# One program instead of three, with the first expert tiles loaded and turned inside the attention's last image

## The chip, the cores and the metric

The kernel runs on one core of a Trainium2 chip. Its engines are TensorE (PE), VectorE (DVE), ScalarE (ACT), GpSimd (POOL) and SyncE (SP, which here only issues transfers). The metric is the device time of one launch in microseconds. Inputs and output lie in the chip's memory.

## What is computed

64 images of 12 channels and 224 x 224 pixels are pooled in patches of 16 x 16 and embedded, 196 tokens of 192 numbers each. One transformer layer follows: attention with random features, and a layer of eight experts of which each token uses its two best.

```python
pooled = x.reshape(B, C, n, K, n, K).sum(axis=(3, 5))
h = einsum('bcij,ce->bije', pooled, channel_weights).reshape(B, n * n, 192)
h = h + attention(layernorm(h))
#   q1 = exp(q_dash - diag - max over features) + eps, k1 = exp(k_dash - diag - one max) + eps
#   out = q1 (k1' v) / (q1 sum(k1)) @ W_proj + b_proj, 12 heads of 16, 44 features
h = h + experts(layernorm(h))
#   top 2 of 8 by x @ Wg, softmax of the two scores as weights
#   y_e = gelu(x @ W1[e] + b1[e]) @ W2[e] + b2[e], 192 -> 384 -> 192
```

## The kernel before

The work has four stages. The pooling (to about 400 us) streams the 154 MB of pixels. The attention goes image by image, 98 tokens in each of two halves, with the result of an image in h2, two rows of tokens per image (h2v). As soon as rows are ready and gated, GpSimd scatters them by expert to the memory region slots_d (`scatter`, one indirect DMA for each of the two chosen experts). The expert stage takes 57 tiles of up to 512 rows from slots_d: 48 of 512 rows and 9 of 256. The last stage reads the two results of each token from y_d, adds them to h2, and writes the output.

The expert stage, tile by tile:
- SP: `place` reads the tile's row and expert from the table `where`, `load_x` loads 512 rows into xin (2 buffers), `load_w1` three pieces of W1 into w1t, `load_w2` b1, W2 and b2. x of tile n+2 waits for ypr_done, W1 for w1_lo, W2 for ys_b of tile n.
- DVE: `centred` applies the layer norm's mean and scale (L1829, four blocks of 128 rows), `turned` makes the low part of the turned x (L1839) and the small columns of weights and destinations, `weight_low` the low part of W1 (L1855, L1857), `results` adds the bias (L1869). `statistics` (L1249) takes the norm statistics of an image.
- PE: `turn` transposes x in p_kd (L1692, L1694), `hidden` is 15 matmuls (L1710 to L1714) of high and low parts into p_qk, p_m, p_qd, `output` 12 matmuls, 6 in a small tile, (L1723) into p_qt.
- ACT: `highs` casts the turned x into its high part (L1777 to L1780), `weight_high` that of W1 (L1787), `tile` is the Gelu (L1766), `weighted` the scaling by the gate (L1758).
- POOL: `send` writes finished rows to y_d by indirect DMA (L1929), between them the scatters of the last images (L477).

In the attention, `turn_rows` (PE, L1493) transposes the attended values of an image into p_kd beside the key features, `turned` (ACT, L1007) copies them to ats, `project` (PE, L1545 and L1547) writes p_m, `rows` (ACT, L1013) copies p_m to h2. p_kd and p_m are also the targets of the expert stage's `turn` and `hidden`.

Of the kernel before, what the change touches and what calls it, by code (L numbers as in the profile page):

```python
# [19 lines left out]
ALU = mybir.AluOpType  # L20
ACT = mybir.ActivationFunctionType
AX = mybir.AxisListType
F32 = mybir.dt.float32
# [9 lines left out]
NT = 2 * B  # L33
# [70 lines left out]
def vit_block(nc, x, cw, w_qkv, w_proj, b_proj, proj, wg, w1, b1, w2, b2, out):  # L104
    with ExitStack() as ctx:
# [128 lines left out]
        fill, end = carve(end, 128, [FSL, SQ, ROW], of=us32)  # L234
        assert end <= T // 2
        xin, end = carve(0, 128, [2, SQ, ROW])
        b1t, end = carve(end, 128, [2, 3])
        b2t, end = carve(end, 128, [2, D])
        hid, end = carve(end, 128, [3, ST])
# [405 lines left out]

        with nc.Block() as block:  # L646

            @block.sync
            def _(sp):
# [38 lines left out]
                for s in range(PSL):  # L688
                    sp.wait_ge(pad_out[s], 16 * SPARE // PSL)

            @block.gpsimd
            def _(pool):
# [148 lines left out]
                pool.wait_ge(tables, 7)  # L841
                for b in range(GB - 2, B):
# [19 lines left out]
                    for n in rows[1:]:  # L862
                        if n % GT == 0:
                            pool.wait_ge(gate_d, GSTEPS * (n // GT + 1))
                        scatter(pool, n)

            @block.scalar
            def _(act):
# [200 lines left out]
                image(B - 1, 1, more=False)  # L1069
                act.wait_ge(kd_ready, 2 * B + 2)  # L1070
                turned(B - 1, 1)
                rows(B - 1)

            @block.vector
            def _(dve):

# [222 lines left out]
                image(B - 1, 1, more=False)  # L1299
                statistics(B - 1)  # L1300

            @block.tensor
            def _(pe):

# [308 lines left out]
                pe.wait_ge(h2_done, B - 1)  # L1613
                project(B - 1, 1)

        with nc.Block() as block:  # L1617

            @block.sync
            def _(sp):  # L1620
                def place(n):

                    return (sp.value_load(where[0:1, bass.ds(n, 1)], min_val=0, max_val=XROWS - ST),
                            sp.value_load(where[0:1, bass.ds(n + TILES, 1)], min_val=0, max_val=NE - 1))

                def load_x(row, s, nq=SQ):

                    sp.dma_start(xin[:, s, 0:nq, :], slots_d[bass.ds(row, 128 * nq), :].rearrange("(p q) n -> p q n", q=nq))\
                      .then_inc(x_ld[s], 16)

                def load_w1(e, s):
                    rows = w1[bass.ds(e, 1)].rearrange("a k n -> (a k) n")
                    sp.dma_start(w1t[:, s, 0:HID], rows[0:128, :]).then_inc(w1_ld[s], 16)
                    for half in range(2):
                        sp.dma_start(w1t[DB * half:DB * half + DB, s, HID:2 * HID], rows[128:D, :]).then_inc(w1_ld[s], 16)

                def load_w2(e, s):
                    sp.dma_start(b1t[:, s, :], b1[bass.ds(e, 1)].rearrange("a (m p) -> (a p) m", p=128),
                                 allow_slow_non_contiguous=True).then_inc(w2_ld[s], 16)
                    sp.dma_start(w2t[:, s, :, :], w2[bass.ds(e, 1)].rearrange("a (m p) n -> (a p) m n", p=128))\  # L1640
                      .then_inc(w2_ld[s], 16)
                    sp.dma_start(b2t[:, s, :], b2[bass.ds(e, 1)].to_broadcast([128, D]))\
                      .then_inc(w2_ld[s], 16)

                for s in range(2):
                    row, e = place(s)
                    load_x(row, s)
                    load_w1(e, s)
                    load_w2(e, s)
                def tiles(first, last):  # L1650
                    with sp.Fori(first // 2, last // 2) as i:
                        for s in range(2):
                            row, e = place(2 * i + s)

                            sp.wait_ge(ypr_done, 4 * i + 2 * s - 2)
                            sp.sem_inc(begun, 1)
                            load_x(row, s)
                            sp.wait_ge(w1_lo, 4 * i + 2 * s - 2)
                            sp.sem_inc(begun, 1)
                            load_w1(e, s)  # L1660

                            sp.wait_ge(ys_b, 2 * i + s - 1)
                            sp.sem_inc(begun, 1)
                            load_w2(e, s)

                tiles(2, EARLY)
                sp.wait_ge(tab_d, TABLED[1])
                for s in range(XSL):
                    sp.wait_ge(hb_out[s], 32 * (NT // XSL))
                for s in range(FSL):  # L1670
                    sp.wait_ge(fill_out[s], 16 * NE // FSL)
                tiles(EARLY, ETILES)
                sp.wait_ge(tab_d, TABLED[2])
                for n in range(ETILES, TILES):
                    row, e = place(n)
                    sp.wait_ge(ypr_done, 2 * n - 2)
                    load_x(row, n % 2, blocks(n))
                    sp.wait_ge(w1_lo, 2 * n - 2)
                    load_w1(e, n % 2)
                    sp.wait_ge(ys_b, n - 1)  # L1680
                    load_w2(e, n % 2)
# [349 lines left out]
```

## Time and profile before

| | us |
|---|---|
| median of 3 runs | 1595.42 (1593.99 to 1595.90) |
| profiled execution, time | 1596.2 |
| its span | 1594.4 |
| TensorE busy | 1134.7 |
| VectorE busy | 1138.5 |
| ScalarE busy | 795.1 |
| GpSimd busy | 639.6 |

The span goes from the first to the last instruction of the profiled execution; 1.8 us of its time lie around it. Busy times are sums over stages with different limits, so none of them is a bound by itself. Every row of the trace is one instruction or several like ones; the square bracket at its end says how long the engine sat idle before it and which event ended the idle time. A q behind an engine's name (SPq, POOLq) marks the engine's sequencer: waits, branches and issues of transfers.

### The profile page before, as it was taken

What the parts mean: (1) busy time and instruction counts of PE and PEld (TensorE: products, weight loads), DVE (VectorE), ACT (ScalarE), POOL (GpSimd) and SP (SyncE); (2) the same over time, 40 slices, a digit from 0 to 9 for tenths busy, and PEclk for the clock granted to TensorE, in tenths of its full rate; (3) what the DMA queues carried; (4) which work ended last, traced back from release to release, by engine and by line L of the source; (5) the groups of instructions that cost most, each with busy time, mean ns of one, the idle gap of its engine ahead of it and who ended that gap; (6) DMA issues with size and microseconds to landing.
All of it is one profiled execution on the core that took longest, in us unless ns stands there. A gap on an engine that the chain in (4) does not pass through costs nothing. (4 is left out here: it accounts for less than half of the span.)

```text
span 1594.4 us, 27588 instructions
## 1 busy us (share of the span) xinstructions
PE 1134.7 (71%) x7812; PEld 926.7 (58%) x7812; DVE 1138.5 (71%) x2559; ACT 795.1 (50%) x2218; POOL 639.6 (40%) x677
## 2 busy tenths in 40 slices
PE   0303234254779999999999998599999999998300
PEld 0203123042458777878778776488888888887300
DVE  5685988989657878788787886377665655655276
ACT  1423323233136666666666665366666666665200
POOL 6000000000013257777777777265676544443100
PEclk9999999999999999999999999799999999999755
DMA  9999999998000111111111111466777665666398
GB/s 378 426 425 375 406 398 424 368 421 302 4 1 2 53 59 39 42 39 39 41 37 42 39 39 49 119 194 194 235 224 218 190 191 180 189 176 191 109 352 328
DMA packets 145346, 300.50 MB, mean 188 GB/s; under 512 B 53377, under 2 KB 112723, under 8 KB 134515
## 3 DMA queue, kind: packets, MB, share of 16 engines
q1 hardware_dynamic: 101404, 243.82, 42.8%
q0 software_dynamic: 22608, 41.29, 7.8%
q10 hardware_dynamic: 21255, 14.48, 2.9%
q8 instruction: 33, 0.54, 0.1%
q14 instruction: 46, 0.38, 0.1%
HBM read 241.65 MB, written 57.50 MB: 188 GB/s over the span
## 5 line engine op out<-in xcount | busy, mean ns | idle before, releaser
L1083 DVE TENSOR_REDUCE h<-h 128x14 f32<-128x3584 f32 x63 | 244.5, 3881 | 74.6 <-DMA h<-in_x_dram 74.6
L1929 POOL DMA_INDIRECT y_d<-work x210 | 205.0, 976 | 224.5 <-ACT work L1758 175.9
L477 POOL DMA_INDIRECT slots_d<-h,work x256 | 251.8, 984 | 68.2 <-issue 63.1
L887 ACT ACTIVATE h<-h 128x256 f32<-128x256 f32 x294 | 117.5, 400 | 230.0 <-DMA h<-in_x_dram 132.4
L1723 PE MATMUL p_qt<-us,work 128*128 128x192 f32 x1260 | 218.3, 329 | 15.9 <-issue 15.8
L1723 PEld LDWEIGHTS p_qt<-us,work 128*128 128x128 f32 x1260 | 203.2, 190 | 29.4 <-issue 29.4
L819 POOL TENSOR_TENSOR work<-work 98x528 f32<-98x528 f32 x128 | 136.3, 1065 | 144.9 <-ACT work L989 87.4
L1839 DVE TENSOR_TENSOR xtr<-p_kd,xtr 128x512 fp32r<-128x512 f32 (+1 forms) x114 | 68.2, 640 | 116.3 <-ACT xtr L1777 116.0
L1535 PE MATMUL p_qt<-kuw,work 128*98 128x104 f32 x1536 | 149.6, 255 | 1.2 <-ACT work L999 1.2
L1535 PEld LDWEIGHTS p_qt<-kuw,work 128*98 128x98 f32 x1536 | 147.5, 167 | 2.8 <-ACT kuw L972 1.3
L1766 ACT ACTIVATE work<-p_qk,work 128x512 f32<-128x512 f32 (+1 forms) x57 | 37.5, 657 | 156.0 <-PE p_qk L1714 153.6
L999 ACT ACTIVATE work<-p_qt 88x392 f32<-88x392 f32 x192 | 90.5, 487 | 11.0 <-PE p_qt L1502 10.5
L984 ACT ACTIVATE work<-p_kd,kmx 98x528 f32<-98x528 f32 x128 | 89.5, 700 | 0.0
L1222 DVE TENSOR_REDUCE qm<-p_qd 98x12 f32<-98x528 f32 x128 | 89.3, 698 | 0.2 <-PE p_qd L1484 0.2
L1217 DVE TENSOR_REDUCE ss<-work 98x24 f32<-98x384 f32 x128 | 70.5, 550 | 24.1 <-ACT work L980 23.3
L786 POOL COPY work<-work 98x384 bf16<-98x384 bf16 (+1 forms) x5 | 3.7, 736 | 206.6 <-DVE work L1169 206.6
L1414 PE MATMUL p_qd<-w,us 128*112 128x264 bf16 x112 | 38.2, 444 | 66.2 <-DVE h L1183 66.2
L1019 ACT CAST us<-p_qd 36x196 f32 (+1 forms) x64 | 20.1, 314 | 121.3 <-PE p_qd L1555 121.3
L1758 ACT ACTIVATE work<-work 128x192 f32<-128x192 f32 x210 | 78.3, 445 | 3.0 <-DVE work L1869 3.0
L1829 DVE TENSOR_SCALAR work<-work 128x192 f32<-128x192 f32 x210 | 67.3, 382 | 16.9 <-DMA work<-slots_d 16.9
L638 POOL DMA_DIRECT2D work<-pooled_d x4 | 2.7, 674 | 185.0 <-DMA pooled_d<-h 142.8
L1370 PE MATMUL p_qk<-h,work 12*98 12x12 f32 x192 | 33.9, 316 | 59.3 <-DMA work<-pooled_d 59.3
(287 smaller groups left out, 2843.4 us busy)
## 6 DMA issues: line engine op xcount, KB each, us to landing
h<-in_x_dram SPq DMA_DIRECT2D x84, 1792.0 KB, 13.1
work<-slots_d SPq DMA_DIRECT2D x48, 400.0 KB, 3.7
work<-y_d SPq DMA_DIRECT2D x64, 294.0 KB
us<-in_L_ffn_W_dram SPq DMA_DIRECT2D x57, 288.0 KB
us<-in_L_ffn_W_dram SPq DMA_DIRECT2D x57, 192.0 KB
us<-in_L_ffn_W_dram SPq DMA_DIRECT2D x114, 96.0 KB
out_dram<-work ACTq DMA_DIRECT2D x32, 294.0 KB
work<-in_L_ffn_b_dram SPq DMA_DIRECT2D x57, 96.0 KB
```

The source lines that it names most:

```text
L477: pool.indirect_dma_start(out=slots_d[:, :], out_offset=bass.IndirectOffsetOnAxis(ap=hbi[:, k, n:n + 1], axis=0), in_=h2v[:, n, :], in_off ...
L819: pool.tensor_tensor(e, e, d.unsqueeze(3).to_broadcast([HT, 2, NH // 2, M]), ALU.mult)\
L887: op = act.activation(part[:, j], part[:, j], ACT.Copy, accum_out=strips[:, r % RING, 3, j:j + 1])
L984: act.activation(ek[:, s, t, :, 0:HALF], p_kd[0:HT, :, 0:HALF], ACT.Exp, bias=kmx[0:HT, 2:3]).then_inc(ek_done, 1)
L999: act.activation(eqt[0:PM, s, 2 * r:2 * r + 2, :], p_qt[0:PM, r % 2, 0:2 * TOK].rearrange("p (a t) -> p a t", a=2), ACT.Exp).then_inc(eq_d ...
L1083: dve.tensor_reduce(strips[:, r % RING, s, :], xt[:, s, :].rearrange("p (k j l) -> p j k l", k=PATCH, l=PATCH), AX.XY, ALU.add).then_inc(p ...
L1217: dve.tensor_reduce(ss[:, s, t, :], sq[:, t, :].rearrange("p (h d) -> p h d", d=HD), AX.X, ALU.add)\
L1222: dve.tensor_reduce(qm[:, s, t, :].rearrange("p (g h) -> p g h", g=2), p_qd[0:HT, :, 0:HALF].rearrange("p g (h m) -> p g h m", m=M), AX.X, ...
L1535: mm = pe.matmul(p_qt[0:HT, 1, col:col + WIN], eqt[:, s, p, HT * t:HT * t + HT], kuw[:, s, at0:at0 + WIN], start=(p == 0), stop=(p == PAIR ...
L1723: mm = pe.matmul(p_qt[:, q // 2, D * (q % 2):D * (q % 2) + D], hid[:, m, 128 * q:128 * q + 128], w2t[:, s, m, :], start=(m == 0), stop=(m ...
L1758: act.activation(ys[:, s, q, :], ys[:, s, q, :], ACT.Copy, scale=ypr[:, s, q, 1:2])\
L1929: pool.indirect_dma_start(out=y_d[:, :], out_offset=bass.IndirectOffsetOnAxis(ap=ydst[:, s, q:q + 1], axis=0), in_=ys[:, s, q, :], in_offs ...
```

## The change

The three programs become one. Each engine's code of the second and third program follows its code of the first without a barrier, and three waits take the barrier's part. SP's loads from y_d wait for ys_out of both buffers, that is for the landing of all writes to y_d. PE's first `hidden` waits for h2_done of the last image, whose rows still lie in p_m. POOL's memset of `fill` waits for att_ps of the last image.

The buffers are laid out anew: xin, b1t, b2t and hid move into us32 (the feature columns of the images, dead behind their image; all that is loaded early fits in the columns of the first 60 images), and fill takes their place in work. POOL's memset of a blank part of xtr goes into the attention, behind the memset of pad at image 6.

In SP's stream the first two tiles' loads stand behind the last row load of the attention:

```diff
+                sp.wait_ge(tab_d, TABLED[0])
+                sp.wait_ge(g_ps, B - 3)
+                firsts = [place(s) for s in range(2)]
+                for s in range(2):
+                    load_w1(firsts[s][1], s)
+                for s in range(XSL):
+                    sp.wait_ge(hb_out[s], 32 * (GT * (NG - 2) // XSL))
+                for s in range(2):
+                    load_x(firsts[s][0], s)
+                for s in range(2):
+                    load_w2(firsts[s][1], s)
-                for s in range(2):
-                    row, e = place(s)
-                    load_x(row, s)
-                    load_w1(e, s)
-                    load_w2(e, s)
...
+                for n in range(TILES, TILES + 2):
+                    sp.wait_ge(ys_out[n % 2], landed(n, n // 2))
                 for s in range(YSL):
                     load(s, s)
```

g_ps counts the projected images, hb_out the landed scatters; the first 28 tiles (EARLY) only hold rows of the first 96 token rows. On the other engines the seam reads:

```diff
 # ACT
                 image(B - 1, 1, more=False)
+                weight_high(0, 0, 0, first=True)
                 act.wait_ge(kd_ready, 2 * B + 2)
                 turned(B - 1, 1)
+                highs(0, first=True)
                 rows(B - 1)
-                weight_high(0, 0, 0, first=True)
-                highs(0, first=True)
                 tile(0, 0, 0, first=True)
 # DVE
                 image(B - 1, 1, more=False)
+                centred(0, 0, 0)
+                weight_low(0, 0)
+                centred(1, 0, 1)
                 statistics(B - 1)
-                centred(0, 0, 0)
-                weight_low(0, 0)
-                centred(1, 0, 1)
                 turned(0, 0, first=True)
 # PE
                 turn_rows(B - 1, 1).then_inc(kd_ready, 1)
-                pe.wait_ge(h2_done, B - 1)
-                project(B - 1, 1)
+                pe.wait_ge(ats_done, B)
                 turn(0, 0, 0, first=True)
+                pe.wait_ge(h2_done, B - 1)
+                project(B - 1, 1)
                 hidden(0, first=True)
 # POOL, behind the last scatter of the attention
+                pool.wait_ge(att_ps, B)
                 pool.memset(fill[:, :, :, :], 0.0).then_inc(tables, 1)
```

TensorE's stream from the last image's turned rows to the first hidden matmul, before:

```order
L1493 MATMUL p_kd<-ident,work 72x98 [waits at_done,ats_done]
L1493 MATMUL p_kd<-ident,work 72x98 x3
L1545 MATMUL p_m<-wvp,ats 98x200 [waits pl_in1,ats_done,h2_done]
L1547 MATMUL p_m<-wvp,ats 98x200
L1545 MATMUL p_m<-wvp,ats 98x200
L1547 MATMUL p_m<-wvp,ats 98x200
L646 UNCONDITIONAL_BRANCH
L1683 UNCONDITIONAL_BRANCH [waits barrier_Pool_Activation_PE_DVE_SP_release]
L1692 MATMUL p_kd<-ident,work 128x128 [waits xn_done]
L1692 MATMUL p_kd<-ident,work 128x128 x3
L1694 MATMUL p_kd<-ident,work 64x128 x4
L1710 MATMUL p_qk<-xtr,w1r 128x512 [waits xt_done,xt_hi,w1_lo,xt_blank]
```

and with the change:

```order
L1802 MATMUL p_kd<-ident,work 72x98 [waits at_done,ats_done]
L1802 MATMUL p_kd<-ident,work 72x98 x3
L1930 MATMUL p_kd<-ident,us 128x128 [waits xn_done,ats_done]
L1930 MATMUL p_kd<-ident,us 128x128 x3
L1932 MATMUL p_kd<-ident,us 64x128 x4
L1854 MATMUL p_m<-wvp,ats 98x200 [waits pl_in1,ats_done,h2_done]
L1856 MATMUL p_m<-wvp,ats 98x200
L1854 MATMUL p_m<-wvp,ats 98x200
L1856 MATMUL p_m<-wvp,ats 98x200
L1949 MATMUL p_qk<-xtr,w1r 128x512 [waits xt_done,w1_lo,xt_hi,h2_done,xt_blank]
```

The eight transposes of tile 0 moved ahead of the four matmuls of the projection of image 63, and the branch with the wait for the barrier is gone. Line numbers differ because code moved: L1802 is L1493, L1930 and L1932 are L1692 and L1694, L1854 and L1856 are L1545 and L1547.

VectorE's stream from the last image's division on, before:

```order
L1282 RECIPROCAL rd<-p_qt 98x24 [waits att_ps]
L1284 TENSOR_TENSOR work<-p_qt,rd 98x288 [waits rd_done]
L1249 BN_STATS bn<-h 98x6 [waits h2_done]
L1249 BN_STATS bn<-h 98x6
L646 UNCONDITIONAL_BRANCH
L1824 UNCONDITIONAL_BRANCH [waits barrier_Pool_Activation_PE_DVE_SP_release]
L1829 TENSOR_SCALAR work<-work 128x192 [waits x_ld0]
L1829 TENSOR_SCALAR work<-work 128x192 x3
L1855 TENSOR_TENSOR w1r<-us,w1r 128x384 [waits w1_hi]
L1857 TENSOR_TENSOR w1r<-us,w1r 64x384
```

and with the change (L1508 is centring, L1534 and L1536 the low part of W1, L1453 the statistics, L1518 the subtraction):

```order
L1486 RECIPROCAL rd<-p_qt 98x24 [waits att_ps]
L1488 TENSOR_TENSOR work<-p_qt,rd 98x288 [waits rd_done]
L1508 TENSOR_SCALAR us<-us 128x192 [waits x_ld0]
L1508 TENSOR_SCALAR us<-us 128x192 x3
L1534 TENSOR_TENSOR w1r<-us,w1r 128x384 [waits w1_hi]
L1536 TENSOR_TENSOR w1r<-us,w1r 64x384
L1508 TENSOR_SCALAR us<-us 128x192 [waits x_ld1]
L1508 TENSOR_SCALAR us<-us 128x192 x3
L1453 BN_STATS bn<-h 98x6 [waits h2_done]
L1453 BN_STATS bn<-h 98x6
L1518 TENSOR_TENSOR xtr<-p_kd,xtr 128x512 [waits xt_hi,xt_ps]
```

Centring of both tiles and the low part of W1 moved ahead of the statistics of image 63.

SyncE's stream at the second border, from the last tile's loads to the first reads of y_d, before:

```order
L1638 DMA work<-in_L_ffn_b_dram 128x3x1
L1640 DMA us<-in_L_ffn_W_dram 128x3x192
L1642 ISA
L1642 DMA work<-in_L_ffn_b_dram 128x192
L1617 UNCONDITIONAL_BRANCH
L1959 UNCONDITIONAL_BRANCH [waits barrier_Pool_Activation_PE_DVE_SP_release]
L1963 DMA work<-y_d 98x768 x8
```

and with the change (L714 and L716 are the last tile's W2 and b2):

```order
L712 ISA [waits ys_b]
L712 DMA us<-in_L_ffn_b_dram 128x3x1
L714 DMA us<-in_L_ffn_W_dram 128x3x192
L716 ISA
L716 DMA us<-in_L_ffn_b_dram 128x192
L765 DMA work<-y_d 98x768 [waits ys_out0,ys_out1]
L765 DMA work<-y_d 98x768 x7
```

The branch and the barrier went, and the first read of y_d has the waits for ys_out.

## Rows read from the trace of the kernel before

**Rows 1.** Stages: start and end, length, busy us by engine, granted clock, DMA share.
```profile
997.00:998.00 1.00, 0.00 (x0) 0.00 (x0) 0.00 (x0) 0.00 (x0) 0.00 (x0) 0.80 0.00 0
1040.00:1080.00 40.00, 38.66 (x221) 34.75 (x219) 31.98 (x100) 25.25 (x49) 27.12 (x29) 1.00 0.70 210
1500.00:1594.00 94.00, 0.00 (x0) 0.00 (x0) 61.34 (x64) 0.00 (x0) 0.00 (x0) 0.50 0.81 308
```

**Rows 2.** Line L646, first border: min/median/max ns, first and last start.
```profile
L646 POOLq DRAIN  x1: 15871/15871/15871, 986.9 to 986.9; - x1
L646 SPq EVENT_SEMAPHORE  x1: 17/17/17, 1003.0 to 1003.0; - x1
```

**Rows 3.** Line L1617, second border.
```profile
L1617 POOLq COMPARE_BRANCH  x1: 38/38/38, 1497.7 to 1497.7; - x1
L1617 POOLq DRAIN  x1: 9045/9045/9045, 1497.8 to 1497.8; - x1
```

**Rows 4.** Timeline of the attention's end: start, length, engine, what, [idle before].
```profile
990.03 0.46 DVE L1284 TENSOR_TENSOR work<-p_qt,rd 98x288 f32<-98x288 f32 x1
...
991.17 0.50 ACT L1007 COPY ats<-p_kd 72x392 f32<-72x392 f32 x1 [3.14 <-PE p_kd L1493]
...
993.38 0.49 ACT L1013 COPY h<-p_m 98x400 f32<-98x400 f32 x1 [1.71 <-PE p_m L1547]
993.91 0.62 DVE L1249 BATCH_NORM_STATS2 bn<-h 98x6 f32<-98x192 f32 x2 [3.42 <-ACT h L1013]
994.58 0.95 POOL L477 DMA_INDIRECT slots_d<-h,work  x1 [0.30 <-issue]
```

**Rows 5.** Timeline of the second border.
```profile
1507.11 74.81 SPq L1963 DMA_DIRECT2D work<-y_d  x64
1512.05 0.96 DVE L1980 TENSOR_TENSOR work<-work 98x768 f32<-98x768 f32 x1 [19.36 <-DMA work<-y_d]
```

**Rows 6.** Timeline of the first tiles of the expert stage.
```profile
1005.04 0.36 SPq L1628 DMA_DIRECT2D work<-slots_d  x1
...
1006.12 1.22 SPq L1635 DMA_DIRECT2D us<-in_L_ffn_W_dram  x2
...
1010.35 0.34 SPq L1628 DMA_DIRECT2D work<-slots_d  x1
...
1016.00 0.77 PE L1710 MATMUL p_qk<-xtr,w1r 128*128 128x512 f32 x1 [4.81 <-DVE xtr L1839]
...
1018.85 1.28 ACT L1766 ACT_TABLE_LOAD   x1 [5.92 <-PE p_qk L1714]
...
1022.06 0.60 PE L1692 MATMUL p_kd<-ident,work 128*128 128x128 f32 x4
...
1023.13 0.59 ACT L1777 CAST xtr<-p_kd 128x512 fp32r<-128x512 f32 x1 [0.18 <-PE p_kd L1694]
...
1023.82 1.28 DVE L1839 TENSOR_TENSOR xtr<-p_kd,xtr 128x512 fp32r<-128x512 f32 x2 [7.46 <-ACT xtr L1777]
...
1024.87 0.83 ACT L1787 CAST w1r<-us 128x768 fp32r<-128x768 f32 x1
...
1026.93 0.53 PE L1710 MATMUL p_qk<-xtr,w1r 128*128 128x512 f32 x1
...
1028.49 0.69 ACT L1766 ACTIVATE work<-p_qk,work 128x512 f32<-128x512 f32 x1 [2.79 <-PE p_qk L1714]
...
1030.47 1.01 POOL L1929 DMA_INDIRECT y_d<-work  x1 [23.08 <-ACT work L1758]
...
1031.60 0.58 ACT L1777 CAST xtr<-p_kd 128x512 fp32r<-128x512 f32 x1
...
1045.62 1.36 DVE L1829 TENSOR_SCALAR work<-work 128x192 f32<-128x192 f32 x4
```

**Rows 7.** Timeline of SyncE, 940 to 1010: the last row loads of the attention.
```profile
946.02 34.43 SPq L667 DMA_DIRECT2D ats<-pooled_d  x5
```

**Rows 8.** Line L1628, the x loads: from issue to landing.
```profile
DMA to landing us min/median/max: 2.5/3.7/4.7
```

## The prediction on record

> **What bounds the kernel now.** I read the stage table first. In 1040 to 1080 us TensorE is busy 38.66 of 40 us at the full granted clock; in the last 94 us no matmul runs and the DMA engines are 0.81 busy [rows 1]. The expert stage is bound by TensorE and the last stage by transfers, and the edit adds work to neither. So I looked at the two places where every engine stands still, the borders of the three programs.
>
> The rows of the border lines name the wait. At the first border POOL's DRAIN starts at 986.9 and lasts 15.87 us, to 1002.8 [rows 2], though POOL's last scatter is issued by 994.58 + 0.95 = 995.5 and the other engines are done earlier (statistics end at 993.91 + 0.62 = 994.5) [rows 4]. At the second POOL leaves its waits for the landings of its last writes at 1497.7 and then drains for 9.05 us, to 1506.9 [rows 3]; the first read of y_d is issued at 1507.11 [rows 5]. The expert stage then starts cold and empty: the first x load at 1005.04, the first matmul of the hidden layer at 1016.00 [rows 6].
>
> **Second border.** The y_d loads wait on SyncE for the same landings (ys_out) that POOL waited for. That wait ended by 1497.7 [rows 3]. The loads move from 1507.11 to 1497.7: 9.4 us. The first sum follows 1512.05 - 1507.11 = 4.9 us behind its load as before [rows 5], and the last 94 us are one stream of transfers that shifts as a whole. ScalarE's output DMAs only move with it. POOL's drain is still to come at the end of the program, but it lies beside some 87 us of transfers; without that cover it would cost its 9 us again. What reads h2v and writes yin has no new wait. Term: -9.4, bounded by 0 (the data or the queue isn't ready before 1507) and 9.4 (nothing precedes the landing).
>
> **First border, when the inputs are there.** In SyncE's order the loads stand behind the row load of image 63. That group of row loads ends at 946.02 + 34.43 = 980.5 [rows 7], and this, not the wait for image 60's projection, sets their start: one to two images ahead of the end. With the loop's branch I take 980.7. Then come two places from the table and six W1 loads ahead of x. A tile's set takes 1010.35 - 1005.04 = 5.3 us to issue; its W1 part 1006.12 + 1.22 - (1005.04 + 0.36) = 1.9; x 0.36; the remaining 3.0 are three w2 and bias loads and one place. With about 0.55 for each of the three, a place is 1.35 us; it is at most 2.0 (release of 1003.0 to the first load) [rows 2, 6]. x of tile 0 is issued at 980.7 + 2 x 1.35 + 2 x 1.9 = 987.2, and lands 3.7 us later (2.5 to 4.7) [rows 8]: 990.9, between 989.7 and 993.3. W1 of tile 0 is issued by 985.3, and ScalarE wants it at 988, in a stretch in which it waits for TensorE anyway (until 991.17, an idle of 3.14 before it) [rows 4]. The wait for the first 96 tokens' scatters holds nothing up if they land like the writes of rows 3, within some 2 us: they are 18 issues before the last at 1.26 us or more each [rows 4], so gone by 972. The loads also lie beside ten scatters, but no engine of the critical chain waits for those.
>
> **First border, the chain.** VectorE is free at 990.03 + 0.46 = 990.5 [rows 4]. Centring four blocks beside a POOL that is issuing took 1.36 [rows 6]: 991.0 to 992.4. The turn of tile 0 is ahead of the projection of image 63 in TensorE's order. Warm it takes 1023.13 - 1022.06 = 1.07 [rows 6]: 993.5. What is queued behind it is project(63), which took 993.38 - 991.67 = 1.7 [rows 4]: 995.2. Beside it ScalarE makes the three casts, 1024.87 - 1023.13 = 1.74 [rows 6], to 995.2, and only then copies image 63 (0.49): 995.7. VectorE's statistics, which stand ahead of its subtraction, add 0.62, the two subtractions 1.28 [rows 6]: 997.7. So the hidden layer starts at 997.7 instead of 1016.00: -18.3. The attention's own end comes 995.7 + 0.62 - 994.5 = 1.8 later than before, which is the price of turning first; it is already in the sum.
>
> Then the clock. Before, tile 0 goes from its first hidden matmul to the cast of the next tile in 1023.13 - 1016.00 = 7.1 us; at full clock the next tile does it in 1031.60 - 1026.93 = 4.7 [rows 6]. The granted clock was still full after 993.4 and fell in the microsecond 997 to 998 (0.80, the mean of 2.4 and 1.2 GHz levels) [rows 1], some 4.2 us after the last matmul. In the new order TensorE's gap is 995.2 to 997.7, 2.5 us, so I let it stay at 2.4 GHz. The loading of ScalarE's table (1.28) is no longer hidden: 1028.49 - 1026.93 = 1.56, plus 1.28, plus three Gelus of 0.69 is 4.9 [rows 6]. Take 4.9: the cast of tile 1 comes at 1002.6 instead of 1023.13. Term: -20.5.
>
> The Trainium skill, "TensorE: Matmul & The Clock Gate", Part 1, says that the low clock is the default, which activity lifts and an idle stretch brings back, and that the point of the change varies from run to run. By it a short gap behind steady work leaves the clock up, and if this gap is not short enough the sum is 2.4 less. The trace agrees on the two levels and shows one such fall, at a longer gap.
>
> **What the rest costs.** Blank memset of xtr, moved into image 6: it is half of a microsecond on POOL and POOL has more than that idle between two images there; 0. The fill memset, 2.8 us and four casts, follows the last scatter: POOL has 23.08 us idle ahead of its first send at 1030.47 [rows 6]; with the stage 20.5 earlier still 10 between 1000 and 1010. Even if the inner work of the drain (7.3 us) is done there anyway, POOL is ready in time. Other addresses for x, hid, biases and fill: 0, since no instruction changes shape. From tile 1 on the order on every engine is that of before, its period set by TensorE, and no event outside the stage pins its end. x of tile 2 waits for the small VectorE operations behind the subtractions; it moves along.
>
> **Sum.** -20.5 - 9.4 = -29.9. The profiled execution took 1596.2 (span 1594.4, 1.8 around it): 1566.3. It is 0.8 above the median of 1595.42, so for the median I say 1565.5.
>
> **Rivals.**
> - *Late x or a cold start.* x lands at 993.3 (+2.3), or the clock falls in the gap (+2.4), or VectorE and POOL hold each other up around the memset. For it: the six W1 loads are ahead of x, and x queues beside scatters. Against it: the first x landed in about 2.9 us beside the same W1 loads (DMA share in the stretch is low). Between 1567.5 and 1570, say 1568.5.
> - *The drain's time was the data's.* If what POOL drains is needed before y_d can be read, the loads issue early and the first sum still comes at 1512: only -20.5, 1574.9. Against it: the landing semaphores were reached by 1497.7 [rows 3]. The trace never shows a read there.
> - *No head start.* The change would not do what it says if the wait for the first 96 scatters holds SyncE until POOL's queue is empty, near 997. Then x lands at about 1001, hidden(0) starts near 1008 and cold, and project(63) is behind it: the first term shrinks to some 8, total -17, 1578. For it: no row shows a scatter's landing.
> - *Slower: loops that are fetched again.* One long program puts the loop bodies elsewhere in the instruction stream. If each pass through a loop had to fetch its body, the price is bounded by the first set after a border, 2.0 against 1.35 for a place: 0.65 us or more per pass. There are 22 passes in attention, 20 in the expert stage and 7 in the last, 49 in all; from 0.61 us a pass the gain is gone, and at 0.75 the time is 1565.5 + 37 = 1602. Against it: the loops exist before too, and the steady tiles show TensorE without a gap [rows 1].
>
> **How the numbers follow.** Forecast 0.68, with a range of its own of 1563.5 to 1567.5; late or cold 0.17; the drain was the data's 0.06; no head start 0.05; slower 0.03; 0.01 unnamed. The range 1562.5 to 1571 takes in the first two. The measurement tells 0.2%, 3.2 us, from no change; all cases but the slower one lie below that, so faster 0.96, same 0.01, slower 0.03.
>
> **What would show it.** No stop of all engines between 995 and 1005; first x load near 987, centring at about 991, the turn of tile 0 before project(63), the granted clock at full throughout, the first hidden matmul near 997.7, the cast of tile 1 near 1002.6; a tile period that is unchanged; the first y_d load 1.5 us behind the last y_d write; POOL's drain beside the last stage. It is wrong if centring waits for x, if the period changes, or if the first sum does not follow the y_d load by 4.9.

## The result, and the profile after

The changed kernel takes 1570.76 us (median of 4 runs, 1569.95 to 1572.94), beside 1594.70 for the kernel before on the same chip (4 runs, 1593.66 to 1595.90): ratio 0.9852, 95% interval 0.9835 to 0.9869. It is faster by 23.9 us where 29.9 were forecast. 0.9852 of 1595.42, the median that the forecast started from, is 1571.8, just above the range of 1562.5 to 1571; the 1570.76 us themselves lie at its edge, inside.

I follow the profiled executions by four marks: the start of image 63's division on VectorE (L1284 before, L1488 after), ScalarE's cast of the turned x of tile 1 (L1777, L1220), the issue of the last y_d write on POOL, and the end of the span. The last column is a second profiled execution of the same changed kernel, which is among the experiments.

| us | before | after | gain | after, again | gain |
|---|---|---|---|---|---|
| start to the last division | 990.03 | 986.30 | 3.7 | 989.51 | 0.5 |
| division to the cast of tile 1 | 33.10 | 18.88 | 14.2 | 18.99 | 14.1 |
| cast of tile 1 to the last y_d write | 472.13 | 472.13 | 0.0 | 472.54 | -0.4 |
| last y_d write to the end | 99.19 | 91.73 | 7.5 | 91.18 | 8.0 |
| span | 1594.4 | 1569.0 | 25.4 | 1572.2 | 22.2 |

The forecast had 20.5 in the second row and 9.4 in the fourth. The expert stage between them is unchanged to the hundredth, which is luck: over the twelve profiles of this document its length lies between 470.67 (run 1) and 474.20 (run 5). The first row is a part of the program that the change hardly touches (only a 0.5 us memset moved into it).

The profile after, SyncE and what TensorE, VectorE, POOL and ScalarE do around the last division (timeline: start, length, engine, line, operation, idle before and what ended it):

```profile
980.17 0.36 SPq L707 DMA_DIRECT2D us<-in_L_ffn_W_dram  x1
...
984.19 0.86 SPq L702 DMA_DIRECT2D us<-slots_d  x2
...
986.30 0.46 DVE L1488 TENSOR_TENSOR work<-p_qt,rd 98x288 f32<-98x288 f32 x1
...
988.96 1.26 DVE L1508 TENSOR_SCALAR us<-us 128x192 f32<-128x192 f32 x4 [2.20 <-DMA us<-slots_d]
...
990.37 1.08 PE L1930 MATMUL p_kd<-ident,us 128*128 128x128 f32 x4 [2.96 <-DVE us L1508]
...
991.31 4.56 DVE L1508 TENSOR_SCALAR us<-us 128x192 f32<-128x192 f32 x4
...
992.11 2.78 POOL L957 MEMSET work<- 128x3200 f32 x1
...
994.37 0.49 ACT L1139 COPY h<-p_m 98x400 f32<-98x400 f32 x1 [0.32 <-PE p_m L1856]
...
995.78 0.61 DVE L1453 BATCH_NORM_STATS2 bn<-h 98x6 f32<-98x192 f32 x2
996.31 1.26 DVE L1518 TENSOR_TENSOR xtr<-p_kd,xtr 128x512 fp32r<-128x512 f32 x2
...
997.84 0.77 PE L1949 MATMUL p_qk<-xtr,w1r 128*128 128x512 f32 x1 [3.50 <-DVE xtr L1518]
```

```profile
1000.39 1.28 ACT L1209 ACT_TABLE_LOAD   x1 [5.53 <-PE p_qk L1953]
...
1005.18 0.59 ACT L1220 CAST xtr<-p_kd 128x512 fp32r<-128x512 f32 x1 [0.18 <-PE p_kd L1932]
```

The stop of 15.87 us [rows 2] is gone, and the order is the one that was described. But three things in it are not: x lands late (VectorE waits 2.20 us for it, behind an issue at 984.19), TensorE waits 2.96 us ahead of the turn, and the second centring takes 4.56 us, where the first takes 1.26. The last one has POOL's memset of `fill` inside it.

The stages after (columns as in [rows 1]):

```profile
984.00:990.00 6.00, 2.43 (x26) 2.07 (x24) 2.43 (x8) 1.55 (x3) 4.48 (x6) 1.00 0.86 261
990.00:991.00 1.00, 0.63 (x3) 0.66 (x4) 0.97 (x3) 0.00 (x0) 0.69 (x2) 0.57 1.10 335
994.00:997.00 3.00, 0.33 (x2) 0.00 (x1) 3.00 (x8) 0.54 (x2) 1.66 (x5) 0.99 0.00 0
997.00:998.00 1.00, 0.16 (x1) 0.20 (x2) 0.95 (x4) 0.00 (x0) 0.00 (x0) 0.50 0.00 0
1000.00:1003.00 3.00, 3.00 (x8) 2.33 (x8) 0.00 (x0) 2.49 (x3) 0.00 (x0) 0.50 0.69 221
1003.00:1004.00 1.00, 1.00 (x4) 0.77 (x4) 0.00 (x0) 0.17 (x1) 0.00 (x0) 0.60 0.18 63
```

The granted clock falls twice: at 990.1, when TensorE has waited for x, to 1.2 GHz (0.57 in that microsecond), back at 993.6; and at 997.0, when it has waited for the subtraction, down to 1003.8. In 984 to 990 the DMA share is 0.86: the loads of two tiles are not spread over time but overlap.

The second border after: last y_d write, POOL's leaving of its waits and its DRAIN, first read, first sum.

```profile
1477.31 0.96 POOL L968 DMA_INDIRECT y_d<-work  x1 [0.30 <-issue]
```

```profile
L650 POOLq COMPARE_BRANCH  x1: 38/38/38, 1479.7 to 1479.7; - x1
L650 POOLq DRAIN  x1: 9045/9045/9045, 1479.9 to 1479.9; - x1
```

```profile
1479.72 6.44 SPq L765 DMA_DIRECT2D work<-y_d  x9
```

```profile
1483.69 0.96 DVE L1598 TENSOR_TENSOR work<-work 98x768 f32<-98x768 f32 x1 [8.95 <-DMA work<-y_d]
```

SyncE issues the first read at 1479.72, at the moment at which POOL sees its writes landed (1479.7), 2.4 us behind the last issue. The drain is as long as before to the nanosecond, 9045, and lies beside the reads.

### The profile page after: what moved, and what is told of

It reads as the page before. It is cut to its first block, busy times and chain, and to the rows that moved or that the text cites. A ratio compares the mean times of both kernels' runs of the same rounds, so it can differ in the third digit from the quotient of the medians.

```text
span 1569.0 us, 27570 instructions
## 1 busy us (share of the span) xinstructions
PE 1132.2 (72%) x7812; PEld 924.0 (59%) x7812; DVE 1141.8 (73%) x2559; ACT 795.0 (51%) x2218; POOL 640.7 (41%) x677
## 4 chain that ended last, share of the span: by engine, by line
PE 52%; DMA 19%; DVE 19%; issue 5%; ACT 3%; SPq 2%; POOL 0%; ACTq 0%; DVEq 0%; POOLq 0%
DMA h<-in_x_dram 14%; PE p_qt L1962 13%; DVE h L1287 6%; PE p_qt L1844 5%; DMA work<-y_d 4%; PE p_m L1854 3%; PE p_m L1822 3%; PE p_m L1856 3%; PE p_qk L1832 2%; DVE work L370 2%; PE p_qt L1811 2%; PE p_qd L1793 2%; DVE h L1387 1%; PE p_kd L1930 1%; PE p_kd L1932 1%
## 5 line engine op out<-in xcount | busy, mean ns | idle before, releaser
L1962 PE MATMUL p_qt<-us 128*128 128x192 f32 x1260 | 218.2, 329 | 15.8 <-issue 15.8
L1962 PEld LDWEIGHTS p_qt<-us 128*128 128x128 f32 x1260 | 203.2, 190 | 28.8 <-issue 28.8
L1518 DVE TENSOR_TENSOR xtr<-p_kd,xtr 128x512 fp32r<-128x512 f32 (+1 forms) x114 | 68.2, 640 | 116.4 <-ACT xtr L1220 116.1
L1209 ACT ACTIVATE us<-p_qk,us 128x512 f32<-128x512 f32 (+1 forms) x57 | 37.5, 657 | 155.5 <-PE p_qk L1953 153.3
L1508 DVE TENSOR_SCALAR us<-us 128x192 f32<-128x192 f32 x210 | 70.6, 398 | 6.6 <-DMA us<-slots_d 6.6
## 6 DMA issues: line engine op xcount, KB each, us to landing
h<-in_x_dram SPq DMA_DIRECT2D x84, 1792.0 KB, 13.1
```

Of the source, the lines that this page charges most:

```text
L1508: dve.tensor_scalar(xin[:, s, q, 0:D], xin[:, s, q, 0:D], xin[:, s, q, W_MEAN:W_MEAN + 1], xin[:, s, q, W_MEAN + 1:W_MEAN + 2], ALU.subtra ...
L1962: mm = pe.matmul(p_qt[:, q // 2, D * (q % 2):D * (q % 2) + D], hid[:, m, 128 * q:128 * q + 128], w2t[:, s, m, :], start=(m == 0), stop=(m ...
```

## The experiments

Each has its times beside runs of the kernel before on the same chip. Ratios are against that kernel; "behind the division" counts from the start of image 63's division.

| | median us | ratio | 95% interval |
|---|---|---|---|
| second border only | 1585.29 | 0.9945 | 0.9932 to 0.9959 |
| first border only | 1583.18 | 0.9932 | 0.9918 to 0.9945 |
| x first | 1565.72 | 0.9829 | 0.9816 to 0.9842 |
| memset late | 1570.03 | 0.9842 | 0.9828 to 0.9855 |
| x first, warm | 1568.01 | 0.9835 | 0.9822 to 0.9849 |
| project first | 1566.14 | 0.9825 | 0.9812 to 0.9839 |
| x first, statistics late | 1564.02 | 0.9814 | 0.9801 to 0.9827 |
| change, warm | 1570.57 | 0.9860 | 0.9845 to 0.9875 |
| all three | 1564.79 | 0.9812 | 0.9793 to 0.9831 |
| change again | 1571.66 | 0.9854 | 0.9832 to 0.9876 |

**1. The second border alone.** The kernel before, with its third program's code behind that of the second:

```diff
+                for n in range(TILES, TILES + 2):
+                    sp.wait_ge(ys_out[n % 2], landed(n, n // 2))
+                for s in range(YSL):
+                    load(s, s)
...
-        with nc.Block() as block:
```

> The kernel before, with only the second border taken away (y_d loads behind ys_out in the same program). My theory: this border is worth what the two traces show from the last y_d write to the end, 99.2 us before and 91.7 after, so 7.5 us: 1587. By the sum of the prediction it is worth 9.4: 1585.3. A rival says that the slower transfers in the first 15 us of the last stage (1.4 to 2.0 us lost) were chance in that one execution: then the length is near 89.8 here. The attention's last division should stand near 990, as before, if the 3.7 us by which the changed kernel got there earlier hang on its code and not on chance.

It gained 8.6 us, and the time is the prediction's 1585.3, not the 1587 of the expectation. In its profile the end behind the last y_d write is 90.33 us (before 99.19), the first read stands 2.41 us behind that write and the first sum 6.40. The first border is untouched: 33.11 from division to cast, 33.10 before. The last division stands at 987.70, not near 990, though all code ahead of it is that of the kernel before. The term of the second border is confirmed.

**2. The first border alone.** The changed kernel, with the last stage in a program of its own again:

```diff
-                for n in range(TILES, TILES + 2):
-                    sp.wait_ge(ys_out[n % 2], landed(n, n // 2))
...
+        with nc.Block() as block:
```

> The changed kernel with the last stage in a program of its own again. My theory: the first border is worth 14.2 us (from the last image's division to the cast of tile 1: 33.1 before, 18.9 with the change), 1580.5, and borders add up: this gain and that of the second alone make the whole one, 21.7, and the other 2 us of the measured 23.9 are chance ahead of the border. The rival: the early arrival at the border (986.3 against 990.0) belongs to the code, then the division stands near 986 here too and the time is 1577 to 1578.

It gained 10.8 us, with 19.07 from division to cast and 100.71 behind the last write. So the shortfall is in the first border, and it is there without the merged last stage. The time missed both values of the expectation (1580.5, and 1577 to 1578). The profile's gain at the border, 33.10 - 19.07 = 14.0 us, lies above the interval of the gain in time, 8.8 to 13.1; 1.5 us of it is lost again in its last stage (100.71 against 99.19), and the rest is not explained. The two parts give 0.55% and 0.68%, 1.23% in sum; the whole gave 1.48%. Each of the three is known to 0.13 to 0.17%, so these runs hardly tell the sum from the whole.

**3. x first.** SyncE loads x of tile 0 ahead of all W1, and x of tile 1 ahead of its W1. The wait for the scatters (hb_out) moves with them, ahead of all these loads:

```diff
-                firsts = [place(s) for s in range(2)]
-                for s in range(2):
-                    load_w1(firsts[s][1], s)
...
-                for s in range(2):
-                    load_x(firsts[s][0], s)
+                firsts = [place(s) for s in range(2)]
+                load_x(firsts[0][0], 0)
+                load_w1(firsts[0][1], 0)
+                load_x(firsts[1][0], 1)
+                load_w1(firsts[1][1], 1)
```

> The changed kernel with SyncE's first loads in the order x0, W1 of 0, x1, W1 of 1, and the wait for the scatters ahead of all. Theory A (x is late, and TensorE falls to the low clock while it waits): x is there before the division, centring starts right behind it (2.2 to 2.7 us earlier), the turn runs at full clock (0.9 less), centring of tile 1 is over before GpSimd's memset (0.9 less), and the hidden layer may run at full clock (up to 2.4 less). The first border gets 3.5 to 6.5 us shorter, the time 1564.3 to 1567.3. Theory B (the transfers are bound by bandwidth there, so what gains for x is lost for W1): no more than 1 us.

Timeline of it, where x no longer is waited for:

```profile
980.55 0.36 SPq L702 DMA_DIRECT2D us<-slots_d  x1
```

```profile
986.22 0.46 DVE L1488 TENSOR_TENSOR work<-p_qt,rd 98x288 f32<-98x288 f32 x1
986.59 1.42 DVE L1508 TENSOR_SCALAR us<-us 128x192 f32<-128x192 f32 x4
...
989.09 1.25 DVE L1508 TENSOR_SCALAR us<-us 128x192 f32<-128x192 f32 x4
991.52 0.62 DVE L1453 BATCH_NORM_STATS2 bn<-h 98x6 f32<-98x192 f32 x2 [1.18 <-ACT h L1139]
```

```profile
988.16 0.63 PE L1930 MATMUL p_kd<-ident,us 128*128 128x128 f32 x4 [0.83 <-DVE us L1508]
...
993.57 0.59 PE L1949 MATMUL p_qk<-xtr,w1r 128*128 128x512 f32 x1 [3.00 <-DVE xtr L1518]
```

Centring starts when VectorE is free, the turn runs at full clock (0.63 instead of 1.08), the second centring is over before the memset starts, and the first hidden matmul comes 7.35 us behind the division (7.67 was forecast, 11.54 measured for the change). The cast of tile 1 comes 13.52 behind it instead of 18.88: 5.4 us, and the time is 5.0 less. What is left above the forecast of 12.6 is the clock: TensorE still stood for 3.00 us ahead of the hidden layer, the clock fell at 993.8, just as that layer began, and hidden to cast took 999.74 - 993.57 = 6.2 us instead of 4.9.

**4. The memset late.** POOL's memset of fill waits until VectorE has made the first two subtractions:

```diff
                 pool.wait_ge(att_ps, B)
+                pool.wait_ge(xt_done, 2)
                 pool.memset(fill[:, :, :, :], 0.0).then_inc(tables, 1)
```

> The changed kernel with GpSimd's memset of fill behind the first tile's two subtractions (a wait for xt_done 2). Theory A: the four blocks of tile 1's centring took 4.56 us because the memset (2.78 us) kept VectorE from its second SBUF port; without it they take 1.3, the statistics follow the copy of image 63 at once, and the border is 0.9 us shorter. Theory B: the centring waited for x of tile 1 to land; then it takes 4 to 5 us again and nothing changes.

```profile
994.69 1.25 DVE L1509 TENSOR_SCALAR us<-us 128x192 f32<-128x192 f32 x4
998.40 0.62 DVE L1454 BATCH_NORM_STATS2 bn<-h 98x6 f32<-98x192 f32 x2 [2.47 <-ACT h L1140]
...
1000.46 0.57 PE L1950 MATMUL p_qk<-xtr,w1r 128*128 128x512 f32 x1 [2.62 <-DVE xtr L1519]
```

Without the memset beside it the second centring takes 1.25 us instead of 4.56, so the memset was the cause. The way from the first centring to the first hidden matmul is 1000.46 - 992.32 = 8.1 us instead of 997.84 - 988.96 = 8.9, so 0.7 of the 3.3 us reached the chain (0.9 was expected). The cast is 17.92 behind the division, 1.0 earlier, but that is not the memset alone: x came 1.0 later than in the change's profile (centring 3.62 behind the division instead of 2.66), and hidden to cast took 6.16 instead of 7.34, since here the clock fell only at 1000.7, with the hidden layer begun. The time, 1570.03, can't be told from the change's: 1 us is below what five runs resolve.

**5. x first, with the clock held up.** As 3, and 22 transposes of the identity into p_qt, which nobody reads, between the projection of image 63 and the first hidden matmul:

```diff
                 project(B - 1, 1)
+                for _ in range(22):
+                    pe.transpose(p_qt[:, 0, 0:128], ident[:, :], ident[:, :])
                 hidden(0, first=True)
```

> The kernel with x first, and 22 needless transposes of the identity (into p_qt, free there) between the last projection and the first hidden layer, so that TensorE has no gap of 3 us. Theory A (the clock's fall costs the first hidden layer up to 2.4 us): the clock stays at full, from the division to the cast of tile 1 it takes 12.4 to 12.7 us instead of 13.5, as ScalarE's table loading then sets it; time 1 us less than with x first alone. Theory B (the cold clock there costs nothing, since ScalarE's 1.28 us of table loading and three Gelus hide it): 13.5 again, no difference.

The granted clock stays full until 1477.1, and division to cast is 12.19, 1.3 less than in 3 (12.4 to 12.7 was expected). The time isn't lower (1568.01 against 1565.72): in its profile attention ended late, the last division at 990.64 against 986.22, and the cast to the last write took 474.20 instead of 471.13. The mechanism is shown at the border; a gain in time is not.

**6. The projection first.** As 3, but TensorE projects image 63 ahead of the turn of tile 0, and ScalarE copies its rows ahead of the casts, as before the change:

```diff
-                pe.wait_ge(ats_done, B)
-                turn(0, 0, 0, first=True)
                 pe.wait_ge(h2_done, B - 1)
                 project(B - 1, 1)
+                pe.wait_ge(ats_done, B)
+                turn(0, 0, 0, first=True)
```

> The kernel with x first, and the projection of image 63 ahead of tile 0's turn again (ScalarE copies image 63 ahead of the casts). It undoes one part of the change. My theory: turning first gains nothing once x is there, since the hidden layer needs the casts and the statistics in either order: the hidden layer starts 6.9 us after the division instead of 7.35, and the border is equal or up to 0.5 us shorter; with x first, time 1565 to 1566. The rival, the change's own idea: the projection hides behind the turn, and putting it first costs 1.0 to 1.6 us.

```profile
991.54 1.28 DVE L1518 TENSOR_TENSOR xtr<-p_kd,xtr 128x512 fp32r<-128x512 f32 x2 [0.27 <-ACT xtr L1220]
```

1566.14 against 1565.72 us, and 12.64 against 13.52 from division to cast, so the price of 1.0 to 1.6 us that the rival gave is refuted. Turning ahead of the last projection is worth nothing here. Both orders wait for VectorE's subtraction. With the turn first it stands behind the statistics, which need the projection, and begins 5.83 behind the division (run 3). With the projection first the statistics are over in time, it waits for ScalarE's cast of the turned x, and begins at 991.54 - 986.62 = 4.9.

**7. x first, the statistics late.** As 3, and VectorE takes the statistics of image 63 behind the subtractions of tile 0:

```diff
                 centred(1, 0, 1)
-                statistics(B - 1)
                 turned(0, 0, first=True)
+                statistics(B - 1)
```

> The kernel with x first, and VectorE's statistics of image 63 behind the first tile's subtractions instead of ahead. If my chain for the border is right (casts done 4.8 us after the division, copy of image 63 at 5.3, statistics 0.62, subtractions 1.28, hidden layer at 7.35), the hidden layer waits only for the copy and the subtractions and starts 5.9 to 6.1 us after the division: 1.3 us less, and TensorE's gap shrinks to 1.5 us, so the clock may stay up. If not the statistics but something else holds the subtraction, it stays at 7.35.

```profile
991.20 1.27 DVE L1518 TENSOR_TENSOR xtr<-p_kd,xtr 128x512 fp32r<-128x512 f32 x2
...
992.39 3.21 DVE L1522 TENSOR_SCALAR work<-us,work 128x4 f32<-128x4 f32 x1
...
992.73 0.47 PE L1949 MATMUL p_qk<-xtr,w1r 128*128 128x512 f32 x1 [1.21 <-DVE xtr L1518]
992.78 2.79 POOL L957 MEMSET work<- 128x3200 f32 x1
```

```profile
988.00:998.00 10.00, 7.73 (x46) 6.35 (x44) 8.48 (x18) 6.84 (x12) 7.48 (x9) 1.00 0.63 168
```

```profile
997.31 0.59 ACT L1220 CAST xtr<-p_kd 128x512 fp32r<-128x512 f32 x1
```

TensorE's gap shrinks to 1.21 us, the hidden layer starts 992.73 - 987.16 = 5.6 us behind the division (5.9 to 6.1 was expected), the granted clock stays at 1.00, and hidden to cast takes 997.31 - 992.73 = 4.6 us where 4.9 was forecast. Division to cast is 10.15 us. At 1564.02 us it is the lowest median here. Its interval lies below that of the change (0.9827 against 0.9835). It is 1.7 us below 3, which the intervals don't separate.

**8. The change, with the clock held up.** The changed kernel with 22 such transposes behind the turned rows of image 63 and 22 behind its projection:

```diff
+                for _ in range(22):
+                    pe.transpose(p_qt[:, 0, 0:128], ident[:, :], ident[:, :])
                 pe.wait_ge(ats_done, B)
                 turn(0, 0, 0, first=True)
                 pe.wait_ge(h2_done, B - 1)
                 project(B - 1, 1)
+                for _ in range(22):
+                    pe.transpose(p_qt[:, 0, 0:128], ident[:, :], ident[:, :])
                 hidden(0, first=True)
```

> The changed kernel as it is (x behind W1), with 22 needless transposes behind the last image's turned rows and 22 behind its projection. It leaves x late and takes away the low clock alone. Theory A (the low clock is a cost of its own): the turn takes 1.1 instead of 2.0, the projection 0.3 less, the hidden layer to the cast 4.9 to 5.0 instead of 7.3: the border is 15.2 to 16.0 instead of 18.9. Theory B (the late x alone is the cause, and the clock hides behind it): 18 or more.

```profile
992.61 0.63 PE L1930 MATMUL p_kd<-ident,us 128*128 128x128 f32 x4 [1.23 <-DVE us L1508]
...
999.49 0.47 PE L1949 MATMUL p_qk<-xtr,w1r 128*128 128x512 f32 x1 [2.06 <-DVE xtr L1518]
```

```profile
1004.06 0.59 ACT L1220 CAST xtr<-p_kd 128x512 fp32r<-128x512 f32 x1
```

With x still late (centring 3.19 behind the division, 0.5 later than in the change's profile), hidden to cast is 4.57 us instead of 7.34, and division to cast 16.19 instead of 18.88 (15.2 to 16.0 was expected). So at least 2.7 of the missing microseconds at this border are the clock, and 3.2 if one counts from the centring on. The time doesn't show them: 1570.57, against 1570.76 and 1571.66 for the change.

**9. All three.** 7 and 4 together.

> x first, statistics(63) behind turned(0), and the fill memset behind the first subtractions. In the profile of x first with late statistics the cast of tile 1 came 10.15 us behind the last division, so what the memset still took there is small. Theory (the three mechanisms add up and nothing else is left at this border): the cast of tile 1 comes 9.5 to 10.5 us behind the division, no VectorE operation is stretched, the tail stays at about 90.7, time 1563 to 1565. Rival (moving the memset behind the subtractions takes VectorE from the hidden tile's small operations instead): the cast is not later but x of tile 2 or the y rows are, stage two is longer than 472.1 by 1 us or more, time 1565 or above.

```profile
993.10 3.21 DVE L1523 TENSOR_SCALAR work<-us,work 128x4 f32<-128x4 f32 x1
```

1564.79 us, not to be told from 7, and 10.14 from division to cast. The added wait had no effect: in 7 POOL's scatters already keep the memset until 5.62 us behind the division, and here it starts at 5.64. So this run is a second sample of 7, and the half of the expectation that no VectorE operation is stretched was wrong. The stretched one is an operation that nothing on the chain waits for. The rival's longer stage two appears (473.90), though by no mechanism of the edit, since the border is that of 7 to the hundredth; the length of that stage scatters as much between other profiles too, like that of 5.

**10. The changed kernel again,** without any edit.

> The changed kernel once more, without any edit. Its two parts alone gave 8.6 and 10.8 us, 19.4 in sum, the whole 23.9; and its profiled execution reached the last division 3.7 us earlier than the kernel before, which I read as chance (when TensorE's clock rose at the start of attention), worth nothing in the mean. Theory (additive, 3.7 is chance): ratio 0.985 to 0.988 and the last division anywhere from 986 to 991; the cast of tile 1 at 18 to 20 us behind the division, the tail 90 to 92. Rival (the single program also makes the attention stage quicker): the last division at 986.3 plus or minus 0.5 again and the ratio 0.985 or below.

Ratio 0.9854, beside 0.9852 the first time, with the last division at 989.51 instead of 986.30 and all else as before (table at the top). The 3.7 us ahead of the border in the first pair of profiles are chance: this program had 0.5 of them, and the same gain in time.

## Why the prediction was wrong

**Second border: right.** The loads went out when the writes had landed, as the step said (2.4 us behind the last issue, where "1.5 us behind" was a little short), and the drain disappeared beside the transfers. In the table it is worth 7.5 and 8.0, in the runs of the part alone 8.6 (its profile 8.9), against 9.4. The 7.5 is the low end of a spread. From the last y_d write to the end the ten profiles without the second border took 89.7 to 91.7 us, 90.8 in the mean, and the two with it (before, run 2) 99.19 and 100.71: a difference of 9.2 us. The first sum follows its read by 3.97 us instead of 4.9 [rows 5], 3.9 to 4.4 in the ten, where the prediction had called any other value than 4.9 a sign of an error; the end of the span came no earlier for it. What scatters is the next 10 us of reading: 218 GB/s after against 248 before, 232 in the repeat:

```profile
1479.70:1489.70 10.00, 0.00 (x0) 0.00 (x0) 3.87 (x5) 0.00 (x0) 0.00 (x0) 0.50 0.79 218
```

```profile
1507.10:1517.10 10.00, 0.00 (x0) 0.00 (x0) 4.82 (x6) 0.00 (x0) 0.00 (x0) 0.50 0.79 248
```

```profile
1483.40:1493.40 10.00, 0.00 (x0) 0.00 (x0) 4.43 (x5) 0.00 (x0) 0.00 (x0) 0.50 0.77 232
```

POOL's drain, which now lies beside just these reads, is not the cause. Run 1 has it beside them too and reads 248 GB/s in its first 10 us, run 5 reads 263, and run 2, where the drain is over before the first read, reads 228.

**The steady stage: right.** Moved buffers and one long program cost nothing that shows (472.13 and 472.13, in a spread of 3.5 us over the twelve profiles); the rival "loops that are fetched again" is out, and so are "no head start" and "the drain's time was the data's".

**First border: the step "x of tile 0 is issued at 987.2, and lands 3.7 us later: 990.9" failed, and with it two others: "I let it stay at 2.4 GHz", and the memset of fill, which was put at nothing.** Centring waited for x, which the prediction had named as a sign of being wrong. The size of the error is 20.5 - 14.2 = 6.3 us.

- *The landing.* The attention ran 3.7 us ahead, so times are best counted from the division. Forecast: issue 2.8 us ahead of the division, landing 0.9 behind it, centring 1.0 behind. Measured: issue 2.1 ahead, centring 2.66 behind, 2.85 in the repeat. Of the 1.7 us some 0.7 is SyncE's, and the rest is the way of the transfer, 988.96 - 984.19 = 4.8 instead of 3.7. It lies just above the upper bound of 4.7 [rows 8]; I had taken the median of the steady stage for a load that is issued behind six W1 loads. In runs 4, 8 and 10, which keep this order, the same way is 5.6, 5.2 and 4.9. Run 3 issues x first, and its two x loads land after 3.7 us each, just the forecast, though the DMA share was 0.78 and 1.00 on their way, against 0.83 for the late one. So the place in the order did it, and not how busy the DMA engines were. The prediction's own bounds for the landing, 989.7 to 993.3, hold the measured one; their upper end comes out with the largest value for a place, 2.0 us (980.7 + 2 x 2.0 + 2 x 1.9 + 4.7 = 993.2).
- *The clock.* "The turn warm takes 1.07" and "I let it stay at 2.4 GHz" both assumed TensorE's waits to be short. The late x made the first wait 2.96 us, and the subtraction came late enough to make the second one 3.50 (2.5 in the forecast). Both times the granted clock fell; the turn took 2.0 instead of 1.07, and hidden to cast 7.34 instead of 4.9. Runs 8 and 7 keep the clock up in two ways, and both give 4.6. The second fall does not hang on the late x alone: in run 3, with x in time, the wait was still 3.00 us and hidden to cast 6.2, so some 1.3 of these 2.4 us would have been lost anyway. The margin that I argued from was one sample, a fall 4.2 us behind the last matmul at the old border. Here it fell 990.1 - 987.4 = 2.7 us behind the last one, and 997.0 - 994.3 = 2.6 (that matmul's end is 997.84 - 3.50). The Trainium skill, "TensorE: Matmul & The Clock Gate", Part 1, says that the point of such a change varies from run to run. The traces agree: behind the same matmuls, the turned rows of image 63, the clock fell after 2.7 us in the change and in its repeat, after 2.6 in run 2 and after 4.0 in run 4.
- *The memset.* It was counted as POOL's idle time, and its meeting with VectorE stood only among the rival's causes. It held VectorE for 4.56 - 1.25 = 3.3 us. That is 0.5 more than the memset's own 2.78, which stays open. Of the 3.3, 0.9 reached the chain, since the statistics could not have begun before 994.37 + 0.49 = 994.9 and began at 995.78. Run 4 shows the cause: with the memset moved, the same centring takes 1.25, and the way from the first centring to the hidden layer is 0.7 shorter. The Trainium skill, "SBUF — State Buffer", "SBUF: two separate sides", has the rule that GpSimd shares a pair of ports with VectorE and that one of the two blocks fully. The trace agrees where centring and the small operation of run 7 (both read and write the on-chip buffer alone) meet the memset, 4.56 and 3.21 us; in run 3 the subtractions beside it, which read p_kd, took their usual 1.26.

The sum of these, laid along the chain of this one profile: x 2.66 - 1.0 = 1.7; the turn at the low clock 0.9; project and casts, where they overlap, 0.4 (the rest of 11.54 - 7.67); the memset 0.9; hidden to cast 7.34 - 4.9 = 2.4: 6.3. The terms were in the prediction as the rival "late x or a cold start", at 2.3 or 2.4, 3 us as a whole, with a chance of 0.17. They were not alternatives. The late landing made the gap that dropped the clock for the turn and lengthened the second one, and the memset met a centring that the late landing had put in its way, so the price is nearly the sum. (For the clock the prediction had 2.4, where its own rows give 7.1 - 4.9 = 2.2.) That is what put the time above the range. With the second border at 9.2 the account nearly closes: 14.2 + 9.2 = 23.4 us, beside 23.9 and 23.1 measured in the two sets of runs.

**What was right in the first border.** With x in time (run 3) the hidden layer starts 7.35 behind the division, forecast 7.67, and the time is 1565.7, forecast 1565.5. That the two agree so well is partly luck: the kernel before ran at 1593.93 beside it, and its ratio would make 1568.1 of 1595.42. That run still lacks the forecast's clock and has a faster second centring. And one reason given for the change's order is void: turning ahead of the projection gains nothing (run 6), since the statistics of the last image stand between the turn and the subtraction. Moving them (run 7) is worth 13.52 - 10.15 = 3.4 us at the border, of which 6.17 - 4.58 = 1.6 is the clock; the time shows 1.7 less, within the noise.

## What to carry to other kernels

When a barrier goes, the first tile behind it depends on the order of its loads: put the load that the chain wants first at the head of the queue (5.4 us at this border and 5.0 in time), and don't price the way of a load behind others at the median of the steady stage. Price a wait on TensorE together with the clock that it drops, as one case and not as two. Look through the engines' small jobs that fill the gap: a memset on POOL beside VectorE's work on the same on-chip memory cost 0.7 to 0.9 us of the chain here, and statistics ahead of a subtraction 3.4 at the border, the clock that they drop included. And take a term of a few microseconds from several profiles: one pair gave 7.5 us for the second border, where all twelve give 9.2.

## What the hardware showed that was not expected

- POOL's DRAIN at the end of a program that has indirect DMAs took 9045 ns at the second border, the same to the nanosecond before, after and in runs 1, 2 and 7, though all writes had landed when it began. The data did not need it, since the reads of the same rows began 0.2 us ahead of it. Beside the transfers of the last stage it costs nothing that shows. At the first border it took 15.87 us, before and in run 1.
- A 128x4 operation of VectorE took 3.21 us beside a memset of 2.79 us on POOL; without it the same operation takes 0.21 (run 4).
- The time at which attention arrives at its last image differs by up to 4.4 us among twelve profiles with the same code ahead of it (986.22 to 990.64). Most of it is there when attention starts: image 0's division is at 469.38 before, at 465.53 in the change and at 468.65 in its repeat. A difference of one pair of profiles ahead of the edit is worth nothing until it repeats.
